# Layers 0 and 1: a pair's turn and projections issued inside the attention of the pair ahead, its output and router inside the next one

## What was changed

In layers 0 and 1 a new generator `chained` takes the place of the loop over pairs on each of the five engines. The normed rows of pair i+1 are turned behind unit 5 of pair i, and its keys, queries and values projected behind unit 6. The attended rows of pair i-1 are turned behind unit 0 of pair i and its output projected behind unit 1; its rows for the router are turned behind unit 3, its logits are made in unit 4 and its ranks in unit 6. The next pair's layernorm on VectorE moves to unit 4. The four idle matmuls ahead of the turn of the normed rows stay with the first pair of each layer and stream only. The first pair's begin and the last pair's end and tail stand alone. Layers 2 and 3 keep their steps. The diff below shows TensorE, GpSimd and most of VectorE; ScalarE and the DMA queue follow the same order of steps.

```diff
@@ -34,6 +34,13 @@
+ENDS = {0: "att", 1: "out", 3: "tail turn"}
+BEGINS = {5: "turns", 6: "project"}
+
+TAIL_UNITS = (4, 6, 7)
@@ -466,27 +473,40 @@
                             mm = nc.tensor.transpose(ps[:, j * P:(j + 1) * P], oT[b][s][:, j * P:(j + 1) * P], ident[:])
                         filled(mm, *k, "oT", b)
 
+                    def for_tail(n):
+                        if tail is not None and n == tail_units[0]:
+                            tail_logits(tail)
+                        if tail is not None and n == tail_units[1]:
+                            ranks(tail)
+
                     more = 0.0 if mask is None else 0.45
                     scores(0, 0)
                     yield "unit", 0.35 + more, 0.0
-                    if tail is not None:
-                        tail_logits(tail)
+                    yield from between(0)
+                    for_tail(1)
                     scores(0, 2)
                     yield "unit", 0.4 + more, 1.2
+                    yield from between(1)
                     scores(1, 0)
                     yield "unit", 0.45 + more, 0.4
                     scores(1, 2)
                     scores_t(0)
                     yield "unit", 2.9 + 3 * more, 0.6
-                    if tail is not None:
-                        ranks(tail)
+                    yield from between(3)
+                    if tail_units[1] == 4:
+                        for_tail(4)
                     weigh(0)
+                    if tail_units[0] == 4:
+                        for_tail(4)
                     yield "unit", 1.2, 0.0
                     scores_t(1)
                     turn_sums(0)
                     yield "unit", 3.0 + 2 * more, 0.8
+                    yield from between(5)
+                    for_tail(6)
                     weigh(1)
                     yield "unit", 1.1, 0.9
+                    yield from between(6)
                     turn_sums(1)
                     yield "unit", 0.45, 1.0
 
@@ -495,12 +515,66 @@
                     project(k, "q", (q, hT[s]), *([(q + "s", hT[s])] if rot else []))
                     yield "q", 0.9 if rot else 0.45, 3.0 if rot else 2.0
                     yield from attend(k, mask, rot, tail)
-                    taken(*k, "oT", NB - 1)
-                    turn(k, att_tok[s], "attT")
+                    turn_attended(k)
                     yield "att", 0.25, 0.5
                     taken(*k, "attT")
                     by_token(k, "out", W(value_out), attT[s], P)
                     yield "out", 0.45, delay
+
+                def turn_attended(k):
+                    taken(*k, "oT", NB - 1)
+                    turn(k, att_tok[s], "attT")
+
+                def chained(phase, layer, mask):
+
+                    def key(i):
+                        return (s, i, layer)
+
+                    def end(i, n):
+                        if ENDS[n] == "att":
+                            turn_attended(key(i))
+                            yield "att", 0.25, 0.3
+                        elif ENDS[n] == "out":
+                            taken(*key(i), "attT")
+                            by_token(key(i), "out", W(layer + "o"), attT[s], P)
+                            yield "out", 0.45, 0.2
+                        else:
+                            tail_turn((s, i, phase))
+                            yield "tail turn", 0.25, 0.5
+
+                    def begin(i, n):
+                        k = key(i)
+                        if BEGINS[n] == "turns":
+                            if phase == "A":
+                                pe.wait_ge(sem[f"c_in{s}"], 16 * (i + 1))
+                                turn((s, i), c_st[s], "ctxT")
+                            turn_normed(k, 0 if i else 4)
+                            yield "turns", 0.5, 0.3 if i else 0.8
+                        else:
+                            if phase == "A":
+                                taken(s, i, "ctxT")
+                            else:
+                                pe.wait_ge(sem[f"ctx_in{s}"], w.next(f"ctx_in{s}", 16))
+                            project(k, "k", (layer + "k", ctxT[s]))
+                            taken(*k, "hT")
+                            project(k, "q", (layer + "q", hT[s]))
+                            by_token(k, "v", W(layer + "v"), ctxT[s], P)
+                            yield "project", 1.35, 0.2 if i else 2.0
+
+                    for n in BEGINS:
+                        yield from begin(0, n)
+                    for i in range(PAIRS):
+                        def between(n):
+                            if n in ENDS and i:
+                                yield from end(i - 1, n)
+                            if n in BEGINS and i + 1 < PAIRS:
+                                yield from begin(i + 1, n)
+
+                        yield from attend(key(i), mask, tail=(s, i - 1, phase) if i else None, tail_units=TAIL_UNITS,
+                                          between=between)
+                    yield from end(PAIRS - 1, 0)
+                    yield from end(PAIRS - 1, 1)
+                    yield from last_tail((s, PAIRS - 1, phase))
 
                 def last_tail(t):
                     tail_turn(t)
@@ -663,37 +737,12 @@
                     yield "out", 3.9, 3.0
 
 
-                for i in range(PAIRS):
-                    tail = (s, i - 1, "A") if i else None
-                    pe.wait_ge(sem[f"c_in{s}"], 16 * (i + 1))
-                    turn((s, i), c_st[s], "ctxT")
-                    yield "load", 0.25, 0.8
-                    k = (s, i, "L0")
-                    taken(s, i, "ctxT")
-                    keys_values(k, "L0k", "L0v")
-                    yield "kv", 0.9, 2.0
-                    turn_normed(k, 4)
-                    if tail is not None:
-                        tail_turn(tail)
-                    yield "turns", 0.5, 0.6
-                    yield from attention(k, 0, "L0q", "L0o", tail=tail)
-                yield from last_tail((s, PAIRS - 1, "A"))
+                yield from chained("A", "L0", 0)
                 yield from mixture((s, "M", 0))
 
 
                 yield "gather", 0.0, 0.0
-                for i in range(PAIRS):
-                    tail = (s, i - 1, "B") if i else None
-                    k = (s, i, "L1")
-                    pe.wait_ge(sem[f"ctx_in{s}"], w.next(f"ctx_in{s}", 16))
-                    keys_values(k, "L1k", "L1v")
-                    yield "kv", 0.9, 3.0 if i else 9.0
-                    if tail is not None:
-                        tail_turn(tail)
-                    turn_normed(k, 4)
-                    yield "turns", 0.5, 0.6
-                    yield from attention(k, None, "L1q", "L1o", tail=tail)
-                yield from last_tail((s, PAIRS - 1, "B"))
+                yield from chained("B", "L1", None)
                 yield from mixture((s, "M", 1))
 
 
...
@@ -965,6 +1027,33 @@
                 def attention(tail=None, coming=None, next_norm=False):
                     yield "q"
                     yield from units(tail, coming, next_norm=next_norm)
+                    yield "att"
+                    root(1)
+                    yield "out"
+
+                def chained(coming):
+
+                    root()
+                    yield from BEGINS.values()
+                    for i in range(PAIRS):
+                        for n in range(STEPS):
+                            if coming and i + 1 < PAIRS and n < 2:
+                                if n == 0:
+                                    pool.wait_ge(sem[f"combined{s}"], w.next(f"combined{s}"))
+                                for j in (2 * n, 2 * n + 1):
+                                    fetch(i + 1, j, back[s], f"gathered{s}")
+                            if n == 4 and i + 1 < PAIRS:
+                                root()
+                            if n == TAIL_UNITS[2] and i:
+                                for j in range(2 * NB):
+                                    send(i - 1, j)
+                            yield "unit"
+                            if n in ENDS and i:
+                                if ENDS[n] == "out":
+                                    root(1)
+                                yield ENDS[n]
+                            if n in BEGINS and i + 1 < PAIRS:
+                                yield BEGINS[n]
                     yield "att"
                     root(1)
                     yield "out"
...
@@ -1585,33 +1681,46 @@
+                            gates_in(tail)
+                        if tail is not None and n == tail_units[1]:
+                            tail_rows(tail)
+                            if tail[2] == "C":
+                                gates_again()
+                        if coming is not None and n == coming_unit:
+                            come(coming)
+
                     maxima(0, 0)
                     if rot:
                         split(qm, qf).then_inc(sem[f"split_ready{s}"], 1)
```

(165 more changed lines are left out.)

69 lines of the change are left out of this document (16 added, 53 removed).

## The program it belongs to

```python
def reference(x, ctx_1024, ...):
    def _L0_xattn_ref(q, k, v, Wq, Wk, Wv, Wo, bq, bk, bv, bo):
        B, T, D, H = (4, 256, 128, 16)
        DK = D // H
...
        qh = _split_heads(q @ Wq.T + bq)
        kh = _split_heads(k @ Wk.T + bk)
        vh = _split_heads(v @ Wv.T + bv)
        scores = jnp.einsum('bhqd,bhkd->bhqk', qh, kh) / jnp.sqrt(jnp.float32(DK))
        tq, tk = (scores.shape[-2], scores.shape[-1])
        causal = jnp.tril(jnp.ones((tq, tk), dtype=bool))
        scores = jnp.where(causal, scores, jnp.float32(-jnp.inf))
        attn = jax.nn.softmax(scores, axis=-1)
        ctx = jnp.einsum('bhqk,bhkd->bhqd', attn, vh)
        merged = ctx.transpose(0, 2, 1, 3).reshape(q.shape[0], tq, D)
        return merged @ Wo.T + bo

    def _L0_ffn_ref(x, gate_w, w1, w2):
...
        gate_logits = jnp.einsum('bsd,ed->bse', x, gate_w)
        top_v, top_i = jax.lax.top_k(gate_logits, TOP_K)
        gates = jax.nn.softmax(top_v, axis=-1)
        combine = jnp.sum(jax.nn.one_hot(top_i, NUM_EXPERTS, dtype=x.dtype) * gates[..., None], axis=-2)
        out = jnp.zeros_like(x)
        for e in range(NUM_EXPERTS):
            h = jax.nn.relu(jnp.einsum('bsd,fd->bsf', x, w1[e]))
            y = jnp.einsum('bsf,df->bsd', h, w2[e])
            out = out + combine[..., e, None] * y
        return out
...
    x = x + _L0_xattn_ref(_layernorm(x, axis=-1), ctx_1024, ctx_1024, ...)
    x = x + _L0_ffn_ref(_layernorm(x, axis=-1), L0_ffn_gate_w, L0_ffn_w1, L0_ffn_w2)
    x = x + _L1_xattn_ref(_layernorm(x, axis=-1), ctx_1024, ctx_1024, ...)
    x = x + _L1_ffn_ref(_layernorm(x, axis=-1), ...)
    x = x + _L2_xattn_ref(_layernorm(x, axis=-1), ctx_1024, ...)
    x = x + _L2_ffn_ref(_layernorm(x, axis=-1), ...)
    x = x + _L3_xattn_ref(_layernorm(x, axis=-1), ctx_1024, ctx_1024, ...)
    x = x + _L3_ffn_ref(_layernorm(x, axis=-1), ...)
    return x
```

## Baseline

| | |
|---|---|
| median of three runs | 3586.08 us |
| the profiled execution, its own time | 3581.99 us |
| span of its profile | 3579.8 us |
| TensorE (PE) busy | 2848.6 us, 80% |
| VectorE (DVE) busy | 1973.4 us, 55% |
| ScalarE (ACT) busy | 1448.0 us, 40% |
| GpSimd (POOL) busy | 635.3 us, 18% |
| mean granted TensorE clock | 0.92 |

### One profiled run, no edit

How to read it: one execution, slowest core, us unless ns; L and a number is a source line. 1 busy time by engine, 2 the same in 40 slices (tenths; PEclk the granted TensorE clock), 3 DMA queues, 4 the chain that set the end, 5 groups by cost and what they waited for, 6 DMA issues and landing times. The chain is left out here.

```text
span 3579.8 us, 63915 instructions
## 1 busy us (share of the span) xinstructions
PE 2848.6 (80%) x24218; PEld 2090.0 (58%) x24306; DVE 1973.4 (55%) x6642; ACT 1448.0 (40%) x3218; POOL 635.3 (18%) x853
## 2 busy tenths in 40 slices
PE   5888877766677898988988989989989979879353
PEld 2444656644564774765756756747657647658252
DVE  2566334367534347656666657666666576554312
ACT  1343333333464664434434434434334334347210
POOL 1122012133211011111111112111121111100303
PEclk8898989977897999999999999999999999989686
DMA  6301545500463620000000000000000000024253
GB/s 244 109 23 52 167 118 175 144 24 26 130 199 101 189 66 7 2 9 7 3 9 7 3 9 7 3 10 6 5 12 3 7 5 3 4 72 130 81 157 97
DMA packets 146512, 217.08 MB, mean 61 GB/s; under 512 B 20377, under 2 KB 99233, under 8 KB 146081
## 3 DMA queue, kind: packets, MB, share of 16 engines
q1 hardware_dynamic: 133920, 187.80, 17.3%
q0 software_dynamic: 12288, 25.19, 2.4%
HBM read 159.83 MB, written 53.08 MB: 59 GB/s over the span
## 5 line engine op out<-in xcount | busy, mean ns | idle before, releaser
L1120 ACT ACTIVATE ex<-bank 128x512 f32<-128x512 f32 x896 | 483.7, 601 | 630.7 <-PE bank L447 439.7
L1584 DVE TENSOR_REDUCE mx<-bank 128x4 bf16<-128x512 f32 x640 | 408.4, 684 | 103.8 <-PE bank L426 57.0
L933 POOL TENSOR_TENSOR rstd<-vare,power 128x2 f32<-128x2 f32 x192 | 135.7, 707 | 1438.8 <-DVE vare L1377 1438.8
L530 PE MATMUL bank<-qm,expert 128*128 128x128 f32 x1872 | 269.4, 291 | 2.3 <-ACT ex L1120 1.4
L999 POOL TENSOR_TENSOR oT<-oT 128x128 f32<-128x128 f32 x256 | 118.7, 464 | 843.9 <-DVE oT L1700 843.9
L942 POOL DMA_INDIRECT sent<-tail_tok,pos x192 | 191.3, 997 | 418.1 <-DVE pos L1512 374.4
L602 PE MATMUL bank<-ev,ex 128*128 128x65 f32 x2048 | 265.3, 272 | 0.0
L602 PEld LDWEIGHTS bank<-ev,ex 128*128 128x128 f32 x2048 | 256.4, 192 | 7.9 <-DVE mx L1584 2.1
L530 PEld LDWEIGHTS bank<-qm,expert 128*128 128x128 f32 x1872 | 248.3, 206 | 6.2 <-issue 6.0
L375 PE MATMUL bank<-hT,wproj 128*128 128x256 f32 x736 | 227.8, 404 | 16.7 <-ACT hT L1083 8.3
L420 PE MATMUL bank<-km,qb 32*128 32x512 bf16 x640 | 133.9, 426 | 133.6 <-DVE mx L1584 39.2
(11 more groups left out here) (208 smaller groups left out, 5223.2 us busy)
## 6 DMA issues: line engine op xcount, KB each, us to landing
expert<-in_moe SPq DMA_DIRECT2D x78, 578.0 KB, 3.9
expert<-in_moe SPq DMA_DIRECT2D x78, 512.0 KB, 3.9
expert<-in_moe SPq DMA_DIRECT2D x78, 384.0 KB, 3.2
sent<-zeros SPq DMA_DIRECT2D x8, 2560.0 KB, 9.1
qm<-sent SPq DMA_DIRECT2D x234, 64.0 KB, 3.5
answered<-qm SPq DMA_DIRECT2D x234, 64.0 KB
ctxT<-ctx_kept SPq DMA_DIRECT2D x32, 128.0 KB, 2.1
wproj<-in_wproj SPq DMA_DIRECT2D x1, 3328.0 KB
```

The source lines that it names most:

```text
L530: mm = nc.tensor.matmul(ps[:, chunk(c)], expert[s][:, t % SLOTS, chunk(c)], t_turned[s][:, t % 2, :], start=True, stop=True)
L1120: give(nc.scalar.activation(ex[s][:, i], ps[:].rearrange("p (i q) -> p i q", i=4), ACT.Exp, scale=SCALE), *key)
L1584: give(nc.vector.tensor_reduce(mx[s][:, b, HB * i:HB * i + HB], ps[:].rearrange("p (i k) -> p i k", i=HB), AX.X, ALU.max), *k, "s", b, i)
```

## Forecast, written ahead of the run

Nothing saturated in layers 0 and 1; TensorE idles in waits the other stream does not cover. Layer 1 40 us, layer 0 15, beside a mixture 10, less 4 at starts and ends: net 61, 3525 us (3455 to 3585).

## On the chip

New time over old: 0.9953, so close to no change.

The changed kernel takes 3569.04 us (median of 11 runs, 3555.12 to 3578.99), the kernel before, run in turn with it, 3586.26 us: ratio 0.9953, 95% interval 0.9935 to 0.9972. It is 17 us faster; 61 us were forecast, and the time lies inside the range of 3455 to 3585.

The account below looks back on a forecast made before the run.

Parts of the forecast that it names:

- Layer 1, 40 us forecast: Layer 1, both streams in attention: half of 8.6 us idle filled, busy part slightly smaller; 5 us times eight pairs, 40 us.
- Layer 0 with both streams, 15 us forecast: Layer 0, 22 us a pair with 3.3 us idle: 1.5 us gained at each of 10 pairs, 15 us.
- Starts and ends, 4 us given back: Starts and ends of layers 0 and 1, which now stand alone: about 4 us of the gain lost again.
- The clock, under 1 us a pair: Layer 1, both streams in attention: a better clock shrinks a pair's busy part by under 1 us, within the 40 us.
- The strongest way to the other side: Waits inside units holding VectorE and TensorE: 2 us more at 28 joints, 15 us gained elsewhere, 3627 us; slower 0.12.

## Looking back

### Why the prediction was right in direction and wrong in size

The direction held: the kernel is 17 us faster (0.9953, interval 0.9935 to 0.9972). The size did not: 61 us were forecast. **The main cause of the measured outcome:** the gain is made in layer 0: its part of the change is worth 0.36% of the time on average over four comparisons, and layer 1's part 0.06%. It shows above all in the 150 us where stream 0 runs alone and a pair went from 28.9 to 20.9 us, and there mostly as a higher granted clock (1.00 instead of 0.79) and not as idle time filled. Where both streams are in attention little of the idle was filled, because the new turn of the next pair's normed rows waits for VectorE: from 90 to 1300 us TensorE waited 77.4 us for them, 11.0 us before.

**Layer 1, 40 us forecast (half of a pair's 8.6 us of idle filled, eight pairs).** This is the step that failed. With layer 1 alone changed the kernel took 1.0015 of the time before (0.9999 to 1.0031), and with the streams woven differently in layers 2 and 3 it took 0.9976 where the unchanged layers took 1.0031; over the four comparisons the part is worth 0.06% of the time, 2 us. In the profiles the last tile of the last mixture of layer 1 started at 1284.6 and 1283.8 us with layer 1 alone changed, at 1285.1 and 1303.3 us in two kernels with neither layer changed, and beside a changed layer 0 it came 5 us later with layer 1's part than without it (1275.8 and 1271.7 against 1270.6 and 1265.9 us). The filled idle was put at 4.3 us a pair; in the stretch where both streams are in the attention of layer 1 it was about 0.9 us (9.4 before, 8.5 after), and the busy part, forecast to shrink, grew from 16.3 to 17.4 us. The forecast took idle time on TensorE, with VectorE at 63 to 69% busy, as room that earlier issue fills. But VectorE's work is also one fixed order of both streams. The normalising of the next pair came behind 8 to 13 us of unbroken VectorE work, and TensorE, in order as well, stood before the turn with both streams behind it. Computing the statistics two units earlier left that wait at 80.3 us and the time unchanged, so the wait is this backlog and not the layernorm's chain. Not all of it is new: with the idle matmuls put back it was 53.7 us, the rest being time that they had filled. The Trainium skill, page "DVE: scalar operands, raw-bit mode, write accounting and state across instructions", section 5, says that the DVE's queue is one in-order queue; the trace agrees, with 8.4 us of VectorE work without a gap ahead of the normalising at 818.8 us.

**Layer 0 with both streams, 15 us forecast.** Also missed: from 200 to 350 us 40 score matmuls passed instead of 54. From 150 to 300 us it was 56 in both kernels, about 21 us a pair, and stream 0's end is slower: its last pair, its router and its plan run beside a stream whose turn waits 8.85 us behind that plan. By 350 us both kernels have issued 104 score matmuls, so the pair of lead is spent, though stream 0's mixture then begins 22 us earlier.

**What the sum left out: stream 0 alone in layer 0.** The distance between two pairs' first score matmuls went from 28.9 to 20.9 us, and 40 score matmuls passed in the first 150 us instead of 32. The mechanism of the forecast, idle time filled, is the smaller part of it: 5.5 us of idle a pair became 4.2. TensorE's busy time fell from 23.4 to 16.7 us, as the granted clock rose from 0.79 to 1.00; with the same matmuls, the idle ones put back, it was 17.5 us. In all seven profiled kernels with layer 0 changed the clock there was 0.92 to 1.00 and a pair took 20.9 to 22.1 us; in the four with layer 0 as before it was 0.79 to 0.87 and 27.2 to 28.9 us. Layer 0 alone changed gave 0.9958 (0.9942 to 0.9975), as much as the whole change.

**Starts and ends, 4 us given back.** The waits there were larger than thought: 8.9, 9.6, 10.1 and 5.9 us at the two plans and at the two first turns of layer 1, which now stand right behind the gather. Shortening them left the ratio at 0.9946 (0.9926 to 0.9966), so they explain little of the missing 44 us.

**The clock, under 1 us a pair.** This term was forecast for layer 1 and was mis-sized both ways. Over the whole stretch with both streams in the attention of layer 1 the clock did not rise (0.78 before, 0.77 after); where stream 0 runs alone in layer 0 it gave the larger part of 8 us a pair. The absent idle matmuls are not the reason: with them put back the clock there was 1.00 and a pair took 20.9 us as well, the mean clock with both streams in layer 0 went from 0.85 to 0.88, and the time stayed (0.9949). Which part of the new order keeps the clock up was not tried, and no run held it fixed. The Trainium skill, page "TensorE: Matmul & The Clock Gate", part 1, says that the default state is throttled and that activity releases it; the rise from 0.85 to 0.88 with the idle matmuls back agrees.

**The strongest way to the other side** named the right mechanism, waits at new joints inside units where VectorE is held. It was put at 2 us for each of 28 joints. The trace shows 77.4 us in 29 waits, 2.7 us each, but some 24 us of them had been filled by idle matmuls, which cost no time, and old waits for attended rows, logits and maxima went. So it took away what layer 1 was to gain and did not turn the kernel round.

**What was not forecast: layers 2 and 3.** Their instructions are the same, but with both layers changed the plan gave them another weave (with either layer alone it kept the old one), with rounds of 256 to 260 us instead of 253 to 256. Holding stream 0 back for the old weave brought rounds of 252.6 us and lost the whole gain (0.9994): the 20.7 us by which stream 0 came later just cancelled the 21.4 us won in six rounds, and the end became 10.7 us longer. Why one weave runs the same round at a granted clock of 0.98 and another at 0.93 was not tried.

### What to carry to other kernels

Idle time on the engine that looks like the bottleneck is not free room for software pipelining (issuing the next item's first steps inside the present one) when a second engine, also in one fixed order, stands between the steps: ask for each step that is moved what the producer's queue holds ahead of it at the new place. Read busy time and granted clock beside the idle time: here the stretch that gained most gained it in the clock. When waits are summed by releaser before and after, compare stretches of the same work and count with them the idle matmuls that ran in them; in a window of fixed length the sum was about the same in kernels that gained and kernels that did not. And where one static plan weaves several streams, an edit of an early stage shifts all later ones by some 0.3%, so test a part of a change under more than one weave before crediting it.

### What the runs showed that was not expected

- The same instructions of layers 2 and 3, woven in another order, took 253 us at a granted clock of 0.98 with TensorE busy 223.7 us, or 256 to 259 us at 0.93 to 0.94 with TensorE busy 232.5 to 234.5 us. The second weave leaves less idle time (24 against 29 us) and is slower. The clock, and not the weave alone, goes with the length: under the second weave, in the profile with the idle matmuls put back, one round took 258.8 us at 0.93 and a later one 249.8 us at 0.97.
- Five stated microseconds of delay in the plan, with no instruction changed, cost 0.31% (0.09 to 0.52%).
- The same instructions in the same order took 141.7 us in the first mixture of stream 0 in the profile of the kernel before and 151.8 us in that of the kernel with only the later weave changed, at granted clocks of 0.99 and 0.93. By the last tile of layer 1 the two profiles stand 18 us apart. A difference of 10 to 20 us between single profiles therefore shows nothing by itself; above, only those that several kernels repeat carry weight.
